# Values of two pairs of blocks in every second slot, three probability buffers, and another order of SyncE's transfers

### What is the reference?

```python
x = x + attention(layernorm(x), ctx)       # x, ctx: (16, 128, 256)
# attention, for each sequence b and head h
q = rotary(Wq @ xn + bq); k = rotary(Wk @ ctx + bk); v = Wv @ ctx + bv
prob = softmax(einsum('bdhn,bdhm->bhnm', q, k) / sqrt(8), axis=-1)   # 256 x 256
o = einsum('bhnm,bdhm->bdhn', prob, v)
out = Wm @ o + bm
...
x = x + shared_expert(layernorm(x)) + routed_experts(layernorm(x))   # top 4 of 16
```

### What was edited?

The values of both halves of a group are multiplied together, the four heads of one half and then those of the other, in slots 2, 4, 6 and in slot 0 of the next step, instead of four in every slot; `pv_done` counts groups instead of pairs. `pt` has three buffers. `vt` is packed: 9 columns for each head (8 values and a one), and a matmul reads the 32 columns that begin at its head. The copies of `o_ps` into `xo` stand one slot later, the second one in slot 1 of the next step. SyncE's step begins with the maxima, then loads the split operands, stores the next ones, and issues the tokens after that (the diff); the slice of weights stays last. The ones for `kbd` come from `rows` instead of `vt`, and VectorE's conversion of the chosen expert numbers to float is left out; names and places of tables that follow from this are not shown.

```diff
...
 CSLOTS = 5
+PSLOTS = 3
+VR = HD + 1
+VW = H * VR + 32 - VR + 1
...
         values_at = here()
-        pt = sb("pt", [P, 2, HJ, N])
-        vt = sb("vt", [P, 2, NC, H, 32])
+        pt = sb("pt", [P, PSLOTS, HJ, N])
+        vt = sb("vt", [P, 2, NC, VW])
         ab = sb("ab", [P, 2, 2, N])
...
-            sp.wait_ge(fill_done, 3)
+            sp.wait_ge(fill_done, 4)
             sp.wait_ge(zero_done, 2)
-            ones = vt[0:2].rearrange("p s c h r -> p (s c h r)").rearrange("p (a n) -> p a n", n=N)
+            ones = rows[0:2].rearrange("p s k r -> p (s k r)")[:, 0:2 * HG * N].rearrange("p (a n) -> p a n", n=N)
             for q in range(0, QSLOTS, 2):
...
             for t in STEPS:
+                if live(t - 1):
+                    load_max(t - 1)
                 if live(t + 1):
                     load_split(t + 1)
-                if live(t - 1):
-                    load_max(t - 1)
+                if live(t + 2):
+                    stage_split(t + 2)
                 if t + 4 >= 3 and live(t + 4):
                     load(t + 4)
-                if live(t + 2):
-                    stage_split(t + 2)
                 if live(t):
...
             sp.wait_ge(t_ready, 16 * B)
-            sp.wait_ge(pv_done, PAIRS * B)
+            sp.wait_ge(pv_done, HG * B)
             sp.dma_start(w2_lo[:].rearrange("p c e n -> p (c e n)").bitcast(F32), w2.rearrange("p c e n -> p (c e n)")).then_inc(w2_loaded, 16)
...
                 pool.memset(kbd[:, q].rearrange("p g j n -> p (g j n)").bitcast(F32), 0.0).then_inc(fill_done, 1)
+            pool.memset(rows[:], 1.0).then_inc(fill_done, 1)
             pool.memset(vt[:], 1.0).then_inc(fill_done, 1)
...
                     pair = PAIRS * b + p
-                    if pair >= 2:
-                        act.wait_ge(pv_done, pair - 1)
-                    act.activation(pt[:, pair % 2, 2 * hh:2 * hh + 2, :].rearrange("p j n -> p (j n)"), t_ps[hh][:, :],
+                    if pair >= PSLOTS:
+                        act.wait_ge(pv_done, (pair - PSLOTS) // NC + 1)
+                    act.activation(pt[:, pair % PSLOTS, 2 * hh:2 * hh + 2, :].rearrange("p j n -> p (j n)"), t_ps[hh][:, :],
                                    ACT.Exp, scale=SCALE).then_inc(exp_done, 1)
...
             def take_xo(b, half):
-                act.wait_ge(pv_done, PAIRS * b + 4 * (half + 1))
+                act.wait_ge(pv_done, HG * b + 2 * (half + 1))
                 if b >= 1:
...
                         take_ab(t + 2, 0)
+                    if p == 1 and live(t - 3):
+                        take_xo(t - 3, 1)
                     if p == 1 and live(t - 1):
...
                         high(t + 2)
-                    if p == 4 and live(t - 2):
+                    if p == 5 and live(t - 2):
                         take_xo(t - 2, 0)
...
                             split_w2(e)
-                if live(t - 2):
-                    take_xo(t - 2, 1)
...
-            def values(b, p):
-                g, c = p // NC, p % NC
-                pe.wait_ge(exp_done, 16 * b + 2 * p + 2)
-                if p % 4 == 0 and b >= 1:
-                    pe.wait_ge(xo_taken, 2 * (b - 1) + p // 4 + 1)
-                if p == 0:
+            def values(b, g):
+                pe.wait_ge(exp_done, 16 * b + 4 * g + 4)
+                if g % 2 == 0 and b >= 1:
+                    pe.wait_ge(xo_taken, 2 * (b - 1) + g // 2 + 1)
+                if g == 0:
                     pe.wait_ge(vt_taken, b + 1)
-                for j in range(HJ):
-                    mm = pe.matmul(bank(o_ps, g)[32 * j:32 * j + 32, :], vt[:, b % 2, c, g * HJ + j, :],
-                                   pt[:, (PAIRS * b + p) % 2, j, :], start=(c == 0), stop=(c == NC - 1))
+                for c in range(NC):
+                    for j in range(HJ):
+                        at = (g * HJ + j) * VR
+                        mm = pe.matmul(bank(o_ps, g)[32 * j:32 * j + 32, :], vt[:, b % 2, c, at:at + 32],
+                                       pt[:, (PAIRS * b + NC * g + c) % PSLOTS, j, :], start=(c == 0), stop=(c == NC - 1))
                 mm.then_inc(pv_done, 1)
...
                         scores_t(t - 2, p)
-                        if p > 0:
-                            values(t - 2, p - 1)
+                        if p in (2, 4, 6):
+                            values(t - 2, p // 2 - 1)
+                    if p == 0 and live(t - 3):
+                        values(t - 3, HG - 1)
                     if p == 0 and live(t + 2):
...
                         project_k(t + 3)
-                if live(t - 2):
-                    values(t - 2, PAIRS - 1)
             pe.wait_ge(plan_step, 19)
...
                 if b == 0:
-                    dve.wait_ge(fill_done, 3)
-                    dve.wait_ge(keyones, 16 * HJ * QSLOTS // 2)
+                    dve.wait_ge(fill_done, 4)
                 if b >= 2:
-                    dve.wait_ge(pv_done, PAIRS * (b - 1))
+                    dve.wait_ge(pv_done, HG * (b - 1))
                 for c in range(NC):
-                    ins = dve.tensor_tensor(vt[:, b % 2, c, :, 0:HD], m_ps[0][:, c * P:(c + 1) * P].rearrange("p (h d) -> p h d", d=HD),
+                    ins = dve.tensor_tensor(vt[:, b % 2, c, 0:H * VR].rearrange("p (h r) -> p h r", r=VR)[:, :, 0:HD], m_ps[0][:, c * P:(c + 1) * P].rearrange("p (h d) -> p h d", d=HD),
                                             bv_sb[:].rearrange("p (h d) -> p h d", d=HD), ALU.add)
...
                     dve.wait_ge(route_step, n + 6)
-                    dve.tensor_copy(idxf[:], idx8[:, 0:TOPK]).then_inc(route_step, 1)
                     dve.reciprocal(wsum[:, 1:2], wsum[:, 0:1]).then_inc(route_step, 1)
                 if part == 6:
-                    dve.wait_ge(route_step, n + 8)
-                    dve.tensor_tensor(onehot[:], idxf[:].unsqueeze(2).to_broadcast([P, TOPK, E]),
+                    dve.wait_ge(route_step, n + 7)
+                    dve.tensor_tensor(onehot[:], idx8[:, 0:TOPK].unsqueeze(2).to_broadcast([P, TOPK, E]),
                                       iota16.unsqueeze(1).to_broadcast([P, TOPK, E]), ALU.is_equal).then_inc(route_step, 1)
...
                 if part == 7:
-                    dve.wait_ge(route_step, n + 9)
+                    dve.wait_ge(route_step, n + 8)
                     if b >= 1:
...
```

More of the change, by code:

```diff
@@ L111, in build @@
         idx8 = sb("idx8", [P, 8], U32)
-        idxf = sb("idxf", [P, TOPK])
         wsum = sb("wsum", [P, 2])
@@ L167, in build @@
             ("xtt", [P, 2, 2, 2 * P], F32R))
[L168 to L171, removed]
+        w2_hi, padrow = over(
+            values_at, route_at, ("w2_hi", [P, 2, E, N], F32R), ("padrow", [P, ROW], F32))
+        tril, big, tab, h1, hu, hs, hst, ysb, xt, meta = over(
+            route_at, end_at, ("tril", [P, E, E], F32), ("big", [P, E, E], F32), ("tab", [P, 10, E], F32),
             ("h1", [P, 2, HID], F32), ("hu", [P, 2, HID], F32), ("hs", [P, 2, 2 * P], F32),
@@ L279, in build @@
         W_ALL = 16 * len(SMALL)
-        ROUTE = 10
+        ROUTE = 9
         STEPS = range(-3, B + 4)
@@ L1138, in _ @@
             one = tab[:, 9, 0:4]
-            dve.wait_ge(pv_done, PAIRS * B)
+            dve.wait_ge(pv_done, HG * B)
             dve.memset(padrow[:, 0:N + 1], 0.0)
```

### What did one profiled run look like?

The page is one execution under the profiler, slowest core; times in us unless marked ns, Lnnn a source line. Parts: engine busy times, 40 slices in busy tenths (PEclk is TensorE's granted clock), DMA queues, the critical chain, the costliest instruction groups (busy, mean ns, idle before and its releaser), DMA issues.

```text
span 665.7 us, 14162 instructions
## 1 busy us (share of the span) xinstructions
PE 542.6 (82%) x3618; PEld 392.7 (59%) x3618; DVE 475.4 (71%) x1326; ACT 343.3 (52%) x898; POOL 274.4 (41%) x299
## 2 busy tenths in 40 slices
PE   3158899999999999999998996408999999999600
PEld 2024556666566665666565663207899998998500
DVE  5056567787687787777885545896888788888577
ACT  1111366566467664666564676715666666666300
POOL 6533222465446553464423333431444444444400
PEclk9666699999799998999998998558999999999855
DMA  4135444354445544453443105263544444442097
GB/s 142 48 116 138 113 107 124 112 145 129 117 131 133 127 127 122 107 138 111 122 133 101 37 33 236 80 165 90 135 123 121 129 116 114 118 123 82 9 365 261
DMA packets 70261, 82.81 MB, mean 124 GB/s; under 512 B 19411, under 2 KB 61786, under 8 KB 70067
## 3 DMA queue, kind: packets, MB, share of 16 engines
q1 hardware_dynamic: 60067, 61.85, 33.1%
q0 software_dynamic: 7104, 17.39, 8.8%
q10 hardware_dynamic: 3024, 2.76, 1.3%
HBM read 47.67 MB, written 36.26 MB: 126 GB/s over the span
## 4 chain that ended last, share of the span: by engine, by line
PE 34%; DMA 33%; SPq 23%; DVE 4%; issue 4%; ACT 1%; POOL 1%; DVEq 0%; POOLq 0%; ACTq 0%
DMA stage<-hl 24%; PE t_ps L861 11%; SPq L327 8%; SPq L339 8%; PE m_ps L883 7%; DMA mstage<-nmt 4%; PE s_ps L850 4%; PE o_ps L873 3%; PE o_ps L696 2%; PE t_ps L684 2%; DMA out<-yo 2%; PE m_ps L752 1%; SPq L348 1%; DVE yh L1229 1%; SPq L313 1%
## 5 line engine op out<-in xcount | busy, mean ns | idle before, releaser
L934 DVE TENSOR_REDUCE nm<-s_ps 128x2 f32<-128x512 f32 x256 | 171.0, 681 | 74.5 <-PE s_ps L673 72.8
L511 ACT ACTIVATE pt<-t_ps 128x512 f32<-128x512 f32 x256 | 139.3, 599 | 66.7 <-PE t_ps L684 65.3
L673 PE MATMUL s_ps<-kbd,qs 96*128 96x512 f32 x256 | 109.2, 504 | 21.9 <-DMA kbd<-stage 16.1
L479 POOL DMA_INDIRECT ys<-ysb,meta x80 | 78.8, 985 | 111.2 <-DVE ysb L1206 109.0
L684 PE MATMUL t_ps<-qs,kbd 104*128 104x256 f32 x512 | 91.6, 298 | 12.1 <-ACT pt L511 7.0
L684 PEld LDWEIGHTS t_ps<-qs,kbd 104*128 104x128 f32 x512 | 78.6, 193 | 30.4 <-ACT pt L511 13.6
L696 PE MATMUL o_ps<-pt,vt 128*32 128x256 f32 x1024 | 83.9, 400 | 0.0
L861 PE MATMUL t_ps<-w_hi,xtt 128*128 x320 | 79.2, 329 | 0.0
L673 PEld LDWEIGHTS s_ps<-kbd,qs 96*128 96x128 f32 x256 | 47.6, 205 | 46.7 <-DMA kbd<-stage 18.1
L458 POOL DMA_INDIRECT xs<-rows,slotu x64 | 65.0, 1016 | 21.6 <-issue 17.5
L430 POOL TENSOR_SCALAR rstd<-mv 128x1 f32<-128x1 f32 x32 | 8.0, 250 | 149.7 <-DVE mv L977 94.4
(11 more groups left out here) (133 smaller groups left out, 1002.1 us busy)
## 6 DMA issues: line engine op xcount, KB each, us to landing
stage<-hl SPq DMA_DIRECT2D x96, 128.0 KB
xt<-xs SPq DMA_DIRECT2D x80, 128.0 KB
yg<-ys SPq DMA_DIRECT2D x16, 512.0 KB, 5.4
qs<-stage SPq DMA_DIRECT2D x16, 384.0 KB
kbd<-stage SPq DMA_DIRECT2D x64, 96.0 KB
w_lo<-w SPq DMA_DIRECT2D x16, 352.0 KB, 8.9
w_lo<-w SPq DMA_DIRECT2D x1, 4096.0 KB, 13.2
x_all<-x SPq DMA_DIRECT2D x16, 128.0 KB, 2.2
```

Of the source, the lines that this page charges most:

```text
L479: pool.indirect_dma_start(ys, bass.IndirectOffsetOnAxis(ap=meta[:, i % LT, 1:2].bitcast(U32), axis=0), ysb[:, i % TS, :], None, bounds_che ...
L511: act.activation(pt[:, pair % 2, 2 * hh:2 * hh + 2, :].rearrange("p j n -> p (j n)"), t_ps[hh][:, :], ACT.Exp, scale=SCALE).then_inc(exp_d ...
L673: mm = pe.matmul(s_ps[hh][:, :], qs[0:QK, b % QSLOTS, g, c * P:(c + 1) * P], kbd[0:QK, b % QSLOTS, g, 2 * hh:2 * hh + 2, :].rearrange("p j ...
L934: dve.tensor_reduce(nm[:, b % 2, at:at + HG * NC + 1:HG * NC], s_ps[hh][:, :].rearrange("p (j n) -> p j n", j=2), AX.X, ALU.max, negate=Tr ...
```

### What were the times without the change?

| what | value |
|---|---|
| time, median of three runs | 663.0 us (654.73 to 663.52) |
| profiled execution: its own time | 667.7 us |
| profiled execution: span of the trace | 665.7 us |
| busy over the span | PE 542.6, PEld 392.7, DVE 475.4, ACT 343.3, POOL 274.4 us |
| chain that ended last | PE 34%, DMA 33%, SPq 23% of the span |
| its largest pieces | DMA stage<-hl 24%, PE L861 11%, SPq L327 8%, SPq L339 8% |
| PE busy and granted clock, 100 to 150 us | 47.98 of 50 us, 1.00 |
| PE busy and granted clock, 150 to 200 us | 48.37 of 50 us, 0.93 |
| PE busy and granted clock, 200 to 250 us | 48.54 of 50 us, 1.00 |
| ACT waiting to write hl for DMA stage<-hl, 150 to 260 us | 8.4 us in 4 waits, longest 2.7 us |

### What happened to the run time?

Change in run time: +4.7%.

The changed kernel takes 691.69 us (median of four runs, 687.76 to 694.53) against 662.09 us before (median of four, 654.73 to 663.52): a ratio of 1.0472, 95% interval 1.0398 to 1.0546. It is slower. The profiled execution has a span of 688.2 us against 665.7 (the execution profiled before took 667.7 us, 5.6 above its median), and the first expert tile starts at 475.2 us against 452.0: the loss arises before the expert tiles, in the attention stage.

What follows compares the result with a forecast made beforehand. SyncE's loop (22.52 us) and TensorE (97% busy) were taken to bound each attention step; about 1.1 us saved in each of some fifteen steps, 16 us, gave 663 - 16 = 647 us, range 632 to 661.

Steps and rivals of the forecast that it cites:

- the new order puts the maxima and the tokens into those 14.16 us: SyncE, attention step: 4.26 us of maxima and tokens moved into the 14.16 us from first stage store to all six landed.
- The rival named in the prediction: Attention stage: maxima's store waits over 5 us, operands late, each step 1 us longer, about 679 us; slower by over 2%: 0.10.
- SyncE's loop: Attention stage, one operands' load to the next, 22.52 us: gains 4.26 - 3 = 1.2 us a step.
- TensorE's saving from the joined values: TensorE, attention stage: four joined pairs of slots' values save 0.15 us each, 0.6 us a step.
- How far TensorE can give way: TensorE, attention step: must also give 1.2 us; 0.6 us from joined values and 0.6 us from idle time.
- the idle 3%: TensorE, busy 97% of the steady windows: its idle rest gives another 0.6 us a step.
- Three buffers and the later copies should make no new wait: Attention stage: the three buffers and later copies were to add no new wait; no size given.

### Why was the prediction wrong?

The forecast was a gain of 16 us, 647 us, with 661 us as its upper end; the change costs 29.6 us. The main cause is that the tokens x were moved behind the stage stores on the same queue, while the layer norm of the next step reads them in its slot 1 and VectorE then waits for them. With only this transposition made in the kernel before, it took 689.4 us against 662.08 (ratio 1.0412, 1.036 to 1.0463). With only this undone in the changed kernel, it took 648.42 us (0.9811, 0.9757 to 0.9866).

- **The step that failed: "the new order puts the maxima and the tokens into those 14.16 us", priced by what they delay in the queue.** The prediction saw that the queue works through its transfers in order, and charged the tokens' bytes to the maxima's store that comes after them. It did not ask who waits for the tokens. Before, they landed 2.2 us after issue and had about 2.2 us to spare (issued at 219.71, statistics at 224.08). Behind six stores of 128 KB they land some 8 us after issue, and they are issued only when these stores are. VectorE then waited 1.99 us in slot 1 in front of a maximum that TensorE needed, TensorE idled 2.02 us, and with that ScalarE's and GpSimd's `hl` came later, and with `hl` the next stores and the next tokens behind them. This closed a loop of its own, 24.20 us in the trace, where five steps before took 22.12 us on the mean. The Trainium skill's page "DMA: Bandwidth & Descriptors" (section "Queues, rings and completion order") says that on each DMA engine descriptors are consumed in ring order; the trace agrees, with 2.2 us for the same 128 KB ahead of the stores and 7.9 behind them.
- **That the need and not the latency costs was shown by a run.** With the tokens at the same late place, but those of one step further ahead, they landed 9.2 us after issue and the kernel took 641.99 us (0.9733, 0.9671 to 0.9796).
- **The rival named in the prediction was not the one that came.** It had the maxima's store wait over 5 us behind the backlog, so that the operands come late, about 679 us. In the changed kernel SyncE waited only 1.5 us a time for that store (18.1 us in 12 waits). With the tokens put back ahead of the stores it did land late, 6.2 to 7.9 us a step in the chain where it was 1.9 to 2.0 before, and the kernel was still faster than before. The direction was the rival's, the mechanism was not.
- **SyncE's loop came out as estimated with the tokens left early, in part by luck.** The maxima and the tokens behind other transfers were to shorten it by 1.2 us, from 22.52 to 21.3; with the tokens put back one step shows 21.31, and 648.42 us is near the 647 forecast. But the tokens then stay outside the stretch that was to hide them. From the operands' load to the first store 3.62 us were saved (8.36 to 4.74), not 4.26, and from there to the next load 2.41 were lost (14.16 to 16.57), not 3: two misses that cancel. Nor is the step typical: five around it take 21.88 us on the mean, against 22.12 before. Over all fifteen steps the mean fell from 20.90 to 19.87 us, so the gain lies mostly outside the steady stretch that the estimate was read from. The maxima in front make it, at least together with the joined values: with SyncE's whole old order and the joined values the kernel took 661.81 us.
- **TensorE's saving from the joined values was sized well and was worth nothing by itself.** Joined values take 1.00 us where two slots took 1.14, 0.14 us for each pair of slots against 0.15 estimated, and TensorE's busy time fell by 10.3 us; with joined values, three buffers and later copies alone the time did not move (1.0009, 0.9974 to 1.0044), and the landing of the stage stores stayed the largest piece of the chain. Whether the maxima in front gain as much without the joined values was not tried.
- **How far TensorE can give way was sized too small.** The prediction counted 0.6 us for the joined values and 0.6 for the idle 3%. With the tokens of one step further ahead a step took 20.4 us, 1.7 less than the 22.12 before. Where the rest comes from was not separated.
- **"Three buffers and the later copies should make no new wait" held** as far as the time shows: together with the joined values, and with SyncE's old order, they cost nothing (661.81 us against 662.08).

### What carries over to other kernels?

When a transfer is moved back in a queue, look at both sides: what it no longer delays, and how long its own reader now waits. Look up the reader's start and the landing before the move; here a slack of 2 us did not bear a landing 8 us after issue. If the late place is good for the others, keep it and ask for the data one step earlier, which took 641.99 us here against 662.08 before. A saving on a busy engine bought nothing here while a loop of transfers and waits took longer than the engine's own work: look for the loop that takes longest.

### What did the runs show of the hardware?

In the trace of the changed kernel a wait of some 2 us on TensorE is followed by slower matmuls. The granted clock in stretches of the changed kernel (stretch: its length, busy us of PE, PEld, DVE, ACT, POOL, then PEclk, DMA share, GB/s):

```profile
203.00:206.00 3.00, 2.93 (x25) 2.11 (x18) 1.19 (x3) 2.52 (x7) 2.09 (x4) 1.00 0.63 180
206.00:208.60 2.60, 0.64 (x5) 0.32 (x3) 1.02 (x3) 1.08 (x3) 0.85 (x1) 1.00 0.66 235
208.60:210.00 1.40, 1.35 (x6) 1.06 (x6) 1.40 (x6) 0.32 (x1) 1.14 (x3) 0.63 0.15 56
210.00:212.00 2.00, 2.00 (x18) 0.73 (x18) 0.35 (x1) 0.76 (x2) 2.00 (x2) 0.50 0.10 25
212.00:214.00 2.00, 1.90 (x12) 1.61 (x12) 1.00 (x3) 0.68 (x2) 1.41 (x2) 0.91 0.56 182
```

TensorE was busy 0.64 of 2.60 us, and right after it the clock fell from 1.00 to 0.50, which is 1.2 of 2.4 GHz, just where four transposed scores and sixteen value matmuls stand: 1.06 us instead of 0.65 and 1.94 instead of 1.07. That is 1.28 us more in a round of 24.20 us, beside the wait itself, and the chain shows the values at 1.84 to 1.87 us in every round from 150 to 260 us. The Trainium skill's page "TensorE: Matmul & The Clock Gate" (Part 1) says that the default state is throttled and that activity releases the throttle; the trace agrees, as TensorE was busy all through those 2 us and the mean clock of the next 2 was 0.91. The kernel before with only the tokens moved behind the stores shows the same: eight value matmuls right behind the wait take 1.08 us, where 0.64 is usual, at a clock of 0.50. With the tokens early or of one step further ahead the clock between 150 and 250 us is 1.00. How much of the 29.6 us the clock alone makes was not separated from the wait by a run.
